# Order of small matmul tiles in a linear-attention block: row halves alternated, score tiles issued along diagonals

## The chip, the core and the metric

The kernel runs on one core of a Trainium2 chip. Its time is that of one execution on the device, in microseconds, for the whole program: loading the input and the weights, sixteen sequences, storing the output. Three executions were timed before the change.

## What is computed

The input x has shape (16, 512, 128): sixteen sequences of 512 tokens with 128 features. All data are fp32. The model is a block with two parts, each followed by a layer norm:

```
q, k, v = x @ Wq.T, x @ Wk.T, x @ Wv.T          # 16 heads of 8 features
phi_q, phi_k = elu(q) + 1, elu(k) + 1
A = phi_q @ phi_k.T inside a chunk, causal mask
num = A @ v + phi_q @ (sum of phi_k.T @ v over all earlier chunks)
den = A.sum(-1) + phi_q @ (sum of phi_k over all earlier chunks) + 1e-6
x = layernorm(x + (num / den) @ Wp.T + bp)
xr, xk = mixes of x with the token before it
x = layernorm(x + sigmoid(xr @ W_r.T) * (relu(xk @ W_k.T)**2 @ W_v.T))
```

The reference uses chunks of 128 tokens. The result does not depend on the size of a chunk, and the kernel uses chunks of 32.

## The kernel before

**Tiles.** A sequence is one unit n, 0 to 15. Its 512 tokens are TT = 4 tiles of E = 128 tokens, and each tile is NB = 4 chunks of C = 32 tokens; there are 16 chunks. The sixteen heads of 8 features are four groups g of four heads j. The features are permuted so that group g lies on partitions 32g to 32g+31, so each product over one group of heads is a product over 32 rows of the TensorE array.

**The attention products.** `scores` makes, for each tile t, chunk b and group g, the product of phi of k (32 rows, 32 columns, the stationary operand) with phi of q spread out by head j (32 rows, 128 columns, moving). The row part of the array is g, and the column part, which is also the partitions of the output, is b; the output goes to PSUM bank g of pA (banks 1 to 4). A unit has 64 such products, issued as two blocks of 32: `scores(n, (0, 1))` and `scores(n, (2, 3))`. VectorE masks them into A_sb. `within_chunks` multiplies A_sb with the values: all 128 rows, 32 columns at column part t, 36 moving columns. `across_chunks` adds to the same outputs the product of phi of q with the state of all chunks before: 64 rows (two head groups, the half k), 32 columns at column part t, 72 moving columns, into bank 3 + k (pAV). Chunk 0 has no state before it, so a half has 15 products. The kernel issues all 15 of half 0 and then all 15 of half 1, and the last one tells VectorE that pAV is complete (av_ps).

**The state.** For each unit TensorE makes the chunk states (line 527, pKV), VectorE masks them into kv (line 440), GpSimd adds them up along the chunks (lines 268 and 272) and the sync queue copies them to state_bd, where each half has its own place (line 185). The sync queue also spreads phi of q (q_by_j, line 193) and the values (v_blocks, line 177), and it loads x and stores the output.

**Order of work.** There is no planner. Each engine has one loop over i, and in it stands, by hand, the work of several units: unit i starts (transpose, q, k, v), unit i-1 gets phi and its transpose, unit i-2 has scores, within and across products, unit i-3 has the output projection, and units i-4 to i-6 have the second part. Waits on semaphores keep the order between engines, and the eight PSUM banks are shared over the iteration. Within one TensorE iteration the order is: kv products (527), the last product of the second part (539, 545), first score block (494), transpose of y (561), second score block (494), x transpose (575), output projection (586), v (597), r (606), within products of two groups (503), transpose of phi (621), within products (503), transpose of x1 (633), q and k (643), within products (503), across products (513), and then the next iteration's kv products.

A fp32 product on TensorE is recorded as two weight loads and two matmuls.

Of the kernel before, what the change touches and what calls it, by code (L numbers as in the profile page):

```python
# [10 lines left out]
def postln_block_kernel(nc, x, Wq, Wk, Wv, Wp, bp, W_r, W_k, W_v, mu_r, mu_k, out):  # L11
# [3 lines left out]
    B, T, E = x.shape  # L15
    H, D = 16, 8
    C = 32
    G = J = 4
    TT = T // E
    NB = E // C  # L20
# [8 lines left out]
    with ExitStack() as ctx:  # L29
        def sb(name, shape, dtype=F32):  # L30
            return ctx.enter_context(nc.sbuf_tensor(name, shape, dtype))
# [4 lines left out]
        def sem(name):  # L36
            return ctx.enter_context(nc.semaphore(name))
# [18 lines left out]
        phiT = sb("phiT", [E, 2, 2, T])  # L56
# [10 lines left out]
        state_bd = sb("state_bd", [E, 2, 2, NCH - 1, GV])  # L67
# [36 lines left out]
        pAV = banks[:, 3:5, 0:2 * NB * GV].rearrange("p k (b g n) -> p k b g n", g=2, b=NB)  # L104
# [16 lines left out]
        av_ps, kv_ps, yT_ps, wp_ps, x1T_ps = sem("av_ps"), sem("kv_ps"), sem("yT_ps"), sem("wp_ps"), sem("x1T_ps")  # L121
# [24 lines left out]
        def live(n):  # L146
            return 0 <= n < B
# [331 lines left out]
        def _(pe):  # L479
            mm = nc.tensor.matmul  # L480
# [6 lines left out]
            def scores(n, tiles_of):  # L487

                for t in tiles_of:
                    for b in range(NB):  # L490
                        tok = E * t + C * b
                        for g in range(G):
                            rows = slice(C * g, C * g + C)
                            last = mm(pA[C * b:C * b + C, g, J * C * t:J * C * t + J * C], phiT[rows, n % 2, 1, tok:tok + C],  # L494
                                      q_by_j[rows, n % 2, :, tok:tok + C], start=True, stop=True)
                return last

            def within_chunks(n, g, first):

                for j in range(J):  # L500
                    h = J * g + j
                    for t in range(TT):
                        mm(pAV[C * t:C * t + C, g // 2, :, g % 2, V1 * j:V1 * j + V1], A_sb[:, n % 2, g, t, j, :],  # L503
                           v_blocks[:, n % 2, t, 1:1 + NB, V1 * h:V1 * h + V1],
                           start=(first and j == 0), stop=False, skip_group_check=True)

            def across_chunks(n, k):
                rows = slice(2 * C * k, 2 * C * k + 2 * C)
                for b in range(NB):
                    for t in range(TT):  # L510
                        ch = NB * t + b
                        if ch > 0:
                            last = mm(pAV[C * t:C * t + C, k, b, :, :], phiT[rows, n % 2, 0, C * ch:C * ch + C],  # L513
                                      state_bd[rows, n % 2, :, ch - 1, :], start=False, stop=(b == NB - 1),
                                      skip_group_check=True)
                return last

            for i in range(B + 6):
                n = i - 2
                if live(n):  # L520
# [4 lines left out]
                    for t in range(TT):  # L525
                        for g in range(G):
                            last = mm(pKV[C * g:C * g + C, t // 2, t % 2, :, :], k_tok[:, t, C * g:C * g + C],  # L527
                                      v_blocks[:, n % 2, t, 0:NB, GV * g:GV * g + GV], start=True, stop=True)
                    last.then_inc(kv_ps, 1)
                n = i - 6  # L530
                if live(n):
# [6 lines left out]
                    for t in range(TT):  # L538
                        last = mm(pF[:, t, :], k_act[:, E * t:E * t + E], wT[:, WFV, :], start=True, stop=True)  # L539
                    last.then_inc(f_ps, 1)  # L540
                n = i - 5
# [4 lines left out]
                n = i - 2  # L546
                if live(n):
                    if n == 0:
                        pe.wait_ge(w_ready, 3)
                    pe.wait_ge(z_read, 2 * min(n + 2, B))  # L550
                    wait(pe, y_ready, n)
                    pe.wait_ge(q_in, J * DMA * (n + 1))
                    scores(n, (0, 1))
                n = i - 3
                if live(n):
# [4 lines left out]
                    for b in range(NB):  # L560
                        last = nc.tensor.transpose(pYT[:, b, :], y[:, b, :], ident[:, :])  # L561
                    last.then_inc(yT_ps, 1)
                n = i - 2
                if live(n):
                    scores(n, (2, 3)).then_inc(A_ps, 1)
                n = i
                if live(n):
# [6 lines left out]
                    for t in range(TT):  # L574
                        last = nc.tensor.transpose(pXT[:, E * t:E * t + E], x_sb[:, n % 2, t, :], ident[:, :])  # L575
# [4 lines left out]
                n = i - 3  # L580
                if live(n):
# [3 lines left out]
                    for t in range(TT):  # L585
                        last = mm(pWP[:, t, :], yT[:, t, :, :].rearrange("p b q -> p (b q)"), wT[:, WP, :], start=True, stop=True)  # L586
                    last.then_inc(wp_ps, 1)
                n = i
                if live(n):
# [6 lines left out]
                    for t in range(TT):  # L596
                        last = mm(pV[:, t, :], xT[:, n % 2, E * t:E * t + E], wT[:, WV, :], start=True, stop=True)  # L597
                    last.then_inc(v_ps, 1)
                n = i - 5
                if live(n):  # L600
# [4 lines left out]
                    for t in range(TT):  # L605
                        last = mm(pR[:, t, :], mixed[:, n % 2, MU_R, E * t:E * t + E], wT[:, WR, :], start=True, stop=True)  # L606
                    last.then_inc(r_ps, 1)
                n = i - 2
# [5 lines left out]
                n = i - 1  # L614
                if live(n):
# [4 lines left out]
                    for t in range(TT):  # L620
                        last = nc.tensor.transpose(pKT[:, t, :], phiT[:, n % 2, 1, E * t:E * t + E], ident[:, :])  # L621
                    last.then_inc(kT_ps, 1)
                n = i - 2
                if live(n):
                    within_chunks(n, 3, True)
                n = i - 4
                if live(n):
# [4 lines left out]
                    for t in range(TT):  # L632
                        last = nc.tensor.transpose(pX1T[:, E * t:E * t + E], x1[:, n % 2, t, :], ident[:, :])  # L633
                    last.then_inc(x1T_ps, 1)
                n = i
                if live(n):
# [5 lines left out]
                    for w in (WQ, WK):  # L642
                        last = mm(pZ[:, w, :], wT[:, w, :], xT[:, n % 2, :], start=True, stop=True)  # L643
# [4 lines left out]
                n = i - 2  # L648
                if live(n):
                    within_chunks(n, 2, False)  # L650
                    pe.wait_ge(state_in, G * DMA * (n + 1))
                    across_chunks(n, 0)
                    across_chunks(n, 1).then_inc(av_ps, 1)


_INS = ["L0_attn_x", "L0_attn_Wq", "L0_attn_Wk", "L0_attn_Wv", "L0_attn_Wp", "L0_attn_bp",
# [20 lines left out]
```

## Time and profile before

| | before |
|---|---|
| median of 3 runs | 270.03 us (269.18 to 271.45) |
| profiled execution | 270.34 us |
| its span, first to last instruction | 268.4 us |
| mean granted TensorE clock | 0.985 |
| TensorE matmul busy | 89% of the span |
| TensorE weight load busy | 66% |
| VectorE busy | 67% |
| ScalarE busy | 62% |
| GpSimd busy | 65% |
| DMA, mean | 86 GB/s |

The profile is of one execution. PE is the matmul side of TensorE and PEld its weight loads. A matmul record runs from the start of a pass to the modelled end of its results, so many records overlap, and the busy time of PE is the time in which at least one is open. The view of busy time by stretches gives for each engine the busy time and, after an x, how many instructions were open in the stretch. Where such a view is asked for one line and each stretch begins just before the first instruction of that line, the number after the x is the number that had started by the end of the stretch. "Issue" in a wait is time in which the engine waited for nothing that the profile shows.

### The profile page before, as it was taken

The numbers are of one execution on the slowest core, as the hardware profiler recorded it, in microseconds if no ns is written. First come the engines' busy times: TensorE is split into PE (matmuls) and PEld (weight loads), VectorE is DVE, ScalarE is ACT, GpSimd is POOL, SyncE is SP. The second block draws the span as 40 slices with busy tenths as digits, with TensorE's granted clock in tenths as the row PEclk, the third lists the DMA queues.
The fourth block names the chain that finished last, engine by engine and source line by source line (L and its number), as shares of the span: only waits on it lengthen the run. The fifth ranks groups of instructions, "written<-read, shape, count | busy, mean of one in ns | idle before, by whom it ended". The sixth has DMA issues, their size and how long they took to land.

```text
span 268.4 us, 14860 instructions
## 1 busy us (share of the span) xinstructions
PE 237.7 (89%) x6439; PEld 177.8 (66%) x6439; DVE 178.6 (67%) x472; ACT 166.1 (62%) x309; POOL 174.4 (65%) x286
## 2 busy tenths in 40 slices
PE   3688898999999999999999999999999998976530
PEld 3456776677776868687777767676877776765320
DVE  6523657684766778585858577775858589697440
ACT  3543343757375676859494946758594938377842
POOL 7124444564775757676877767566878777868682
PEclk9999999999999999999999999999999999999985
DMA  4342433423332242424242243424242322320112
GB/s 114 87 124 61 110 86 94 116 66 90 76 92 69 68 135 74 123 65 132 62 136 62 83 120 85 124 57 131 59 136 62 104 46 67 88 80 18 39 40 78
DMA packets 33760, 23.20 MB, mean 86 GB/s; under 512 B 4000, under 2 KB 29600, under 8 KB 33696
## 3 DMA queue, kind: packets, MB, share of 16 engines
q1 hardware_dynamic: 33696, 22.27, 30.6%
q8 instruction: 50, 0.82, 1.4%
q14 instruction: 14, 0.11, 0.2%
HBM read 4.72 MB, written 4.19 MB: 33 GB/s over the span
## 4 chain that ended last, share of the span: by engine, by line
PE 74%; POOL 10%; issue 4%; DMA 3%; DVE 3%; SPq 3%; ACT 2%; POOLq 0%; ACTq 0%; DVEq 0%
PE banks L494 11%; PE banks L643 10%; PE banks L503 8%; PE banks L597 6%; PE banks L527 6%; PE banks L513 5%; PE banks L539 5%; PE banks L586 4%; PE banks L545 4%; PE banks L606 4%; PE banks L575 3%; PE banks L621 3%; POOL rstd L235 3%; PE banks L561 3%; PE banks L633 3%
## 5 line engine op out<-in xcount | busy, mean ns | idle before, releaser
L268 POOL TENSOR_TENSOR state<-kv,state 128x36 f32<-128x36 f32 x48 | 26.9, 560 | 50.1 <-DVE kv L440 47.5
L387 DVE TENSOR_TENSOR A_sb<-banks,causal 128x512 f32<-128x512 f32 x64 | 39.7, 683 | 19.6 <-PE banks L494 19.6
L494 PE MATMUL banks<-q_by_j,phiT 32*32 32x128 f32 x2048 | 35.5, 279 | 3.7 <-issue 1.9
L494 PEld LDWEIGHTS banks<-q_by_j,phiT 32*32 32x32 f32 x2048 | 23.6, 103 | 20.6 <-issue 17.9
L235 POOL TENSOR_TENSOR rstd<-var_eps,minus_half 128x4 f32<-128x4 f32 x32 | 34.0, 1062 | 2.7
L503 PEld LDWEIGHTS banks<-v_blocks,A_sb 128*32 128x32 f32 x2048 | 22.5, 109 | 18.2 <-issue 15.7
L290 ACT ACTIVATE x<-z,shift,rstd 128x128 f32<-128x128 f32 x64 | 26.3, 483 | 9.9 <-POOL z L279 8.6
L394 DVE BATCH_NORM_STATS2 stats<-z 128x6 f32<-128x128 f32 x128 | 27.8, 280 | 5.6 <-POOL z L279 5.0
L503 PE MATMUL banks<-v_blocks,A_sb 128*32 128x36 f32 x2048 | 28.8, 200 | 2.0 <-issue 1.6
L643 PE MATMUL banks<-xT,wT 128*128 128x512 f32 x64 | 30.3, 596 | 0.0
L418 DVE SCALAR_TENSOR_TENSOR mixed<-x1T,one_minus_mu,mu_x 128x512 f32<-128x512 f32 x16 | 12.8, 797 | 25.6 <-ACT mu_x L368 25.6
L290 ACT ACTIVATE o_sb<-z,shift,rstd 128x128 f32<-128x128 f32 x64 | 26.3, 488 | 5.6 <-POOL shift L237 5.6
L272 POOL TENSOR_TENSOR state<-kv,state 128x144 f32<-128x144 f32 x48 | 27.2, 566 | 3.8
L251 POOL TENSOR_TENSOR xb<-x_sb,bias_row 128x512 f32<-128x512 f32 x16 | 20.5, 1283 | 7.4 <-DVE z L406 5.4
L279 POOL TENSOR_TENSOR z<-rk,x 128x512 f32<-128x512 f32 x16 | 21.2, 1325 | 2.4 <-DVE rk L457 2.4
L329 ACT ACTIVATE xT<-banks 128x512 f32<-128x512 f32 x16 | 9.6, 599 | 20.5 <-PE banks L575 20.5
L597 PE MATMUL banks<-wT,xT 128*128 128x128 f32 x128 | 18.9, 293 | 3.4 <-ACT xT L329 3.1
L322 ACT ACTIVATE yT<-banks 128x512 f32<-128x512 f32 x16 | 9.6, 597 | 19.4 <-PE banks L561 19.4
L450 DVE SCALAR_TENSOR_TENSOR phiT<-e_z,r_z 128x1024 f32<-128x1024 f32 x16 | 19.5, 1216 | 1.7 <-ACT e_z L303 1.7
L302 ACT ACTIVATE r_z<-banks 128x1024 f32<-128x1024 f32 x16 | 16.4, 1025 | 5.6 <-PE banks L643 5.6
L317 ACT ACTIVATE k_relu<-banks 128x512 f32<-128x512 f32 x16 | 9.6, 598 | 16.3 <-PE banks L545 16.3
L597 PEld LDWEIGHTS banks<-wT,xT 128*128 128x128 f32 x128 | 16.3, 199 | 4.9 <-issue 3.5
(65 smaller groups left out, 481.8 us busy)
## 6 DMA issues: line engine op xcount, KB each, us to landing
v_blocks<-v_blocks SPq DMA_DIRECT2D x64, 72.0 KB
state_bd<-state SPq DMA_DIRECT2D x64, 67.5 KB
x_sb<-in_L_attn_x SPq DMA_DIRECT2D x16, 256.0 KB, 3.2
q_by_j<-phiT SPq DMA_DIRECT2D x64, 64.0 KB, 1.9
out<-o_sb SPq DMA_DIRECT2D x16, 256.0 KB, 3.1
w_in<-in_L_attn_Wq SPq DMA_DIRECT2D x1, 64.0 KB, 2.6
w_in<-in_L_attn_Wk SPq DMA_DIRECT2D x1, 64.0 KB, 2.4
w_in<-in_L_attn_Wv SPq DMA_DIRECT2D x1, 64.0 KB, 2.2
```

Source lines behind the costliest of these rows:

```text
L235: nc.gpsimd.tensor_tensor(rstd[:, k, :], var_eps[:, k, :], minus_half[:, :], ALU.pow).then_inc(rstd_ready, 1)
L251: nc.gpsimd.tensor_tensor(xb[:, n % 2, :, :], x_sb[:, n % 2, :, :], bias_row[:, :].unsqueeze(1).broadcast_to([E, TT, E]), ALU.add).then_in ...
L268: nc.gpsimd.tensor_tensor(state[:, t, 0, :], kv[:, t - 1, 0, :], state[:, t - 1, 0, :], ALU.add).then_inc(state_ready, 1)
L272: nc.gpsimd.tensor_tensor(state[:, :, b, :], kv[:, :, b, :], state[:, :, b - 1, :], ALU.add).then_inc(state_ready, 1)
L279: nc.gpsimd.tensor_tensor(z2[:, n % 2, :, :], rk[:, :, :], x1[:, n % 2, :, :], ALU.add).then_inc(z2_ready, 1)
L290: last = nc.scalar.activation(dst[:, t, :], src[:, t, :], ACT.Identity, bias=shift[:, k, t:t + 1], scale=rstd[:, k, t:t + 1])
L387: nc.vector.tensor_tensor(A_sb[:, n % 2, g, :, :, :].rearrange("p t j q -> p (t j) q"), pA[:, g, :].rearrange("p (a q) -> p a q", q=C), ca ...
L394: nc.vector.bn_stats(stats[:, k, t, :], src[:, t, :]).then_inc(stats_ready, 1)
L494: last = mm(pA[C * b:C * b + C, g, J * C * t:J * C * t + J * C], phiT[rows, n % 2, 1, tok:tok + C], q_by_j[rows, n % 2, :, tok:tok + C], s ...
L503: mm(pAV[C * t:C * t + C, g // 2, :, g % 2, V1 * j:V1 * j + V1], A_sb[:, n % 2, g, t, j, :], v_blocks[:, n % 2, t, 1:1 + NB, V1 * h:V1 * h ...
L597: last = mm(pV[:, t, :], xT[:, n % 2, E * t:E * t + E], wT[:, WV, :], start=True, stop=True)
L643: last = mm(pZ[:, w, :], wT[:, w, :], xT[:, n % 2, :], start=True, stop=True)
```

## The change

`across_chunks` loses its parameter k. The loop over the halves becomes the innermost one, so the products of half 0 and half 1 for the same chunk follow each other. The single call carries the increment of av_ps on its last product, as the second call did. `scores` keeps its set of products: for a tile t it now takes s from 0 to 3 and g from 0 to 3 and the chunk b = (g + s) mod 4, so that products that follow each other within one s differ in row part and in column part. Before, four products in a row had the same column part. No other line changes.

```
             def scores(n, tiles_of):
                 for t in tiles_of:
-                    for b in range(NB):
-                        tok = E * t + C * b
+                    for s in range(NB):
                         for g in range(G):
+                            b = (g + s) % NB
+                            tok = E * t + C * b
                             rows = slice(C * g, C * g + C)
                             last = mm(pA[C * b:C * b + C, g, ...], phiT[rows, n % 2, 1, tok:tok + C],
                                       q_by_j[rows, n % 2, :, tok:tok + C], start=True, stop=True)
...
-            def across_chunks(n, k):
-                rows = slice(2 * C * k, 2 * C * k + 2 * C)
+            def across_chunks(n):
                 for b in range(NB):
                     for t in range(TT):
                         ch = NB * t + b
-                        if ch > 0:
-                            last = mm(pAV[C * t:C * t + C, k, b, :, :], phiT[rows, n % 2, 0, C * ch:C * ch + C],
-                                      state_bd[rows, n % 2, :, ch - 1, :], start=False, stop=(b == NB - 1),
-                                      skip_group_check=True)
+                        for k in range(2):
+                            rows = slice(2 * C * k, 2 * C * k + 2 * C)
+                            if ch > 0:
+                                last = mm(pAV[C * t:C * t + C, k, b, :, :], phiT[rows, n % 2, 0, C * ch:C * ch + C],
+                                          state_bd[rows, n % 2, :, ch - 1, :], start=False, stop=(b == NB - 1),
+                                          skip_group_check=True)
                 return last
...
-                    across_chunks(n, 0)
-                    across_chunks(n, 1).then_inc(av_ps, 1)
+                    across_chunks(n).then_inc(av_ps, 1)
```

## Rows read from the trace of the kernel before

**Rows 1.** The page, part 1: busy us (share of span), instructions.
```profile
PE 237.7 (89%) x6439; PEld 177.8 (66%) x6439; DVE 178.6 (67%) x472; ACT 166.1 (62%) x309; POOL 174.4 (65%) x286
```

**Rows 2.** Busy time by stretch: length, busy (instructions) per engine, clock, DMA.
```profile
120.00:134.40 14.40, 14.40 (x404) 10.84 (x402) 10.64 (x30) 10.17 (x20) 10.65 (x17) 1.00 0.37 100
```

**Rows 3.** Waits of PE, 110 to 220 us: total us, times, longest.
```profile
PE banks L494 <- issue: 0.7, 2, 0.6
PE banks L503 <- issue: 0.5, 1, 0.5
```

**Rows 4.** Timeline of PE: start us, length us.
```profile
138.91 1.03 PE L513 MATMUL banks<-state_bd,phiT 64*32 64x72 f32 x60
139.87 1.19 PE L527 MATMUL banks<-v_blocks,k_tok 128*32 128x144 f32 x32
...
144.52 1.07 PE L494 MATMUL banks<-q_by_j,phiT 32*32 32x128 f32 x64
```

**Rows 5.** Busy time by stretch, L513 alone: PE, PEld, clock, DMA.
```profile
138.90:138.99 0.09, 0.08 (x4) 0.08 (x8) 1.00 0.16 23
138.90:139.00 0.10, 0.09 (x5) 0.09 (x9) 1.00 0.14 20
138.90:139.12 0.22, 0.21 (x12) 0.21 (x16) 1.00 0.06 9
138.90:139.13 0.23, 0.22 (x14) 0.22 (x18) 1.00 0.06 9
138.90:139.20 0.30, 0.29 (x19) 0.29 (x23) 1.00 0.13 31
138.90:139.30 0.40, 0.39 (x30) 0.39 (x37) 1.00 0.22 61
138.90:139.70 0.80, 0.79 (x59) 0.79 (x60) 1.00 0.50 134
138.90:139.74 0.84, 0.83 (x60) 0.83 (x60) 1.00 0.51 138
```

**Rows 6.** The same view, L494 alone, second score block.
```profile
144.50:144.63 0.13, 0.11 (x16) 0.11 (x29) 1.00 0.08 9
144.50:144.76 0.26, 0.24 (x32) 0.24 (x33) 1.00 0.07 9
144.50:144.83 0.33, 0.31 (x32) 0.24 (x33) 1.00 0.07 9
144.50:144.84 0.34, 0.32 (x33) 0.24 (x33) 1.00 0.07 8
144.50:145.10 0.60, 0.58 (x44) 0.49 (x51) 1.00 0.05 9
144.50:145.20 0.70, 0.68 (x56) 0.59 (x63) 1.00 0.05 7
```

**Rows 7.** The same view, L503 alone, the block before L513.
```profile
138.50:138.70 0.20, 0.19 (x21) 0.19 (x24) 1.00 0.00 0
138.50:138.80 0.30, 0.29 (x32) 0.29 (x32) 1.00 0.00 0
```

**Rows 8.** Instructions of one line: ns min/median/max, first and last start.
```profile
L513 PE MATMUL banks<-state_bd,phiT x60: 222/223/247, 138.9 to 139.7; 64*32 64x72 f32 x60
...
L494 PE MATMUL banks<-q_by_j,phiT x64: 264/268/292, 144.5 to 145.3; 32*32 32x128 f32 x64
```

**Rows 9.** Timeline of PE, blocks behind a DMA wait.
```profile
41.68 1.06 PE L494 MATMUL banks<-q_by_j,phiT 32*32 32x128 f32 x64 [1.00 <-DMA q_by_j<-phiT]
...
225.63 1.03 PE L513 MATMUL banks<-state_bd,phiT 64*32 64x72 f32 x60 [0.92 <-DMA state_bd<-state]
```

**Rows 10.** Timeline of PE, a pause inside a score block.
```profile
175.59 0.70 PE L494 MATMUL banks<-q_by_j,phiT 32*32 32x128 f32 x35 [0.55 <-issue]
```

**Rows 11.** The page, part 3: DMA queue, packets, MB, share.
```profile
q8 instruction: 50, 0.82, 1.4%
```

**Rows 12.** Timeline of DVE behind the across block.
```profile
139.97 0.22 DVE L425 TENSOR_SCALAR den<-banks 128x64 f32<-128x64 f32 x1 [1.12 <-PE banks L513]
```

## The prediction

> **What bounds the kernel now.** I read the page's first parts, then busy time by period, then TensorE's waits, then the order of its blocks, and at last the starts inside single blocks. TensorE is busy for 89% of the span [rows 1]. In a settled iteration (14.4 us) it is busy for all of it at a granted clock of 1.00, while DVE, ACT and POOL each have under 10.7 us of work [rows 2]. Between 110 and 220 us the only waits on its record are three pauses called issue, 1.2 us in all [rows 3]; none is for data. So the settled time is the sum of TensorE's blocks, and a block that gets shorter shortens the iteration, as long as the other engines keep up: they have over 3 us to spare in each. A fp32 product shows as two matmul records, each with its weight load, so I speak of passes: 60 in an across block, L513 (15 products in each half), and 64 in each of the two score blocks, L494 [rows 4].
>
> **The across block, as it is.** It starts at 138.91 and the next block at 139.87 [rows 4]. Passes start in fours: the fifth between 138.99 and 139.00, the 13th between 139.12 and 139.13 [rows 5]. Four column tiles run side by side, each free again after half of that distance, about 62.5 ns; only the first gap is longer, 80 to 90 ns from 138.91 to the fifth, and I take 87. Near 139.20 the rate rises: from 19 to 30 between 139.20 and 139.30. That is the second row half, which begins while the first is still running. Then it falls again, to 29 passes in the 0.40 us up to 139.70. The 60th starts by 139.74, the 59th before 139.70; I take 0.80 us from the first start to the last. So only about a quarter of the block has both halves at work, because all 15 products of the upper half stand in the queue ahead of the lower ones.
>
> **What alternation does.** It removes no instruction, adds none, and moves no DMA or wait: the one increment still hangs on the last product. With k innermost, eight tiles (two halves, four columns) take work from the start. Two things can then limit the block.
> - The tiles. 60 passes over eight tiles are eight rounds: 87 + 6 x 62.5 = 0.46 us from first to last start. Saved: 0.80 - 0.46 = 0.34 us. That is the best end.
> - The supply of instructions. The score block shows it, because there sixteen tiles are in play and tiles cannot be the limit for long. 16 passes have started by 144.63 and 32 by 144.76, with 33 loads by then; the 33rd only between 144.83 and 144.84; later 12 per 0.1 us, 44 to 56 [rows 6]. So 32 passes and their 32 loads are in flight, and further ones get in as earlier ones complete, at 8.3 ns a pass. The L503 block runs at 11 or 12 per 0.1 us too, with a shape that streams only 36 columns, 21 to 32 [rows 7]: the rate of 8.3 ns does not come from the shape. In the across block a pass takes 247 ns (the first) or 223 ns to complete [rows 8]. The 33rd pass can follow the first's completion at 0.247 + 0.027 = 0.274 us after the block's start, the 34th the completion of the second one, (0.087 + 0.223) + 0.027 = 0.337 us, where 0.027 is what the score block shows between a completion and the next start (first start 144.52 [rows 4], 0.292 to complete [rows 8], 33rd start by 144.84 [rows 6]). From 0.345 us the 18th to 30th product come at 16.7 ns each: 0.345 + 12 x 0.0167 = 0.545 us, and the second pass of the last one 0.0875 us later: 0.63 us. Saved: 0.80 - 0.63 = 0.17 us.
>
> I take 0.17, since the supply is seen in two other blocks and lies above the tile limit. The far end on the bad side is that both halves get in each other's way; that is a rival below. The gap of 0.15 us between the last start and L527 [rows 4, 5] stays: it was there with a full queue, and by my sum the across block's instructions are in by 0.56 us, so at 0.78 us 0.22 / 0.00417 = 53 instructions of L527 have arrived.
>
> **The scores.** The edit only permutes the sixteen (row, column) tiles within a 128-token tile. Before, four neighbours share a column and differ in row, and every fourth step changes both. Each tile comes back after sixteen products in both orders, and each still writes its own bank and partitions. The first sixteen start in about 0.1 us, 6.7 ns each, across both kinds of step [rows 6], and L513's first four, which differ in column alone, start within 0.09 us [rows 5]. The rest is bounded by completion and supply, which do not ask for the tile. I put the change at zero. Ends: if the second sixteen products ran like the first, a score block would be 64 x 6.7 ns, 0.43 us, with one 0.05 us gap 0.48 us instead of 0.80; on the other side I allow one more gap of 0.027 us (above) in each of 32 blocks, 0.9 us.
>
> **Which iterations pay.** Sixteen across blocks, 16 x 0.17 = 2.8 us at most. In iteration two TensorE waits before the scores at 41.68 for the q_by_j DMA [rows 9], which the across block just before does not release: minus one. The wait for state_bd at 225.63 [rows 9] is fed by L527 through DVE and POOL, thus by earlier across blocks, so it shifts with them and costs nothing. Then the pauses called issue, as the 0.55 us before 175.59, within a block, where nothing of the program is waited for [rows 10]. The page has an instruction queue that moved 0.82 MB in 50 packets [rows 11], and in the 110 us of [rows 3], 7.6 iterations, there are three such pauses, so about six in sixteen iterations. I read them as refills of the instruction stream. A refill that is underway during the across block does not get faster with it. The across block and the 64 instructions before it are 184 of some 806 in an iteration [rows 2]; 6 x 184 / 806 = 1.4, so up to two iterations give their gain back. Left are 13: 13 x 0.173 = 2.25 us.
>
> Next in line where TensorE arrives earlier: DVE's den, which waits 1.12 us for the block already, and what follows it [rows 12]. All follow the block, so they move with it.
>
> **Sum.** The profiled execution took 270.34 us (span 268.4 and 1.9 around it). 270.34 - 2.25 = 268.1. That execution lies 0.3 us over the median of the runs, 270.03, so against the median I say 267.8 us, 0.8% less.
>
> **A rule beside the rows.** The Trainium skill, "TensorEngine Tiling (Array Packing)", section Tiling Modes, counts eight tiles in the 64x32 mode and lets tiles work independently. By that rule alone the block would be tile limited and the time that of the first rival. The trace agrees as far as both halves overlap near 139.25, and no row shows eight at work for a whole block.
>
> **Rivals.**
> - *Eight tiles at full rate.* The 0.46 us block: 13 x 0.34 = 4.4 us, 265.6 us. For it: the half-to-half overlap runs at 11 in 0.1 us without slowing. Against it: no block in the trace sustains more than 12 per 0.1 us after its first 32, and this needs 16. Chance 0.17.
> - *The gain is given back.* More refills fall into the shorter stretch, or another cap on starts. Result 269.6 to 270.3 us. For it: the pauses are there already, 0.4 us each on average [rows 3], which is the gain of two iterations. Against: the number of instructions is the same and most iterations show no pause. The Trainium skill, "TensorE: Matmul & The Clock Gate", in the section on 56 ns against 53.3 ns, states that start to start never drops below about 25 ns; by it the block could not get shorter at all. The trace differs: 60 starts in 0.80 us are 13 ns each. Chance 0.19.
> - *The halves exclude each other: slower.* Both halves of a column tile write the same partitions, in banks 3 and 4. If alternating made them take turns, the block would need 15 rounds of four, 15 x 62.5 = 0.94 us, and with the 87 ns of a first round each time, 1.3 us: 0.14 to 0.50 us more, 272.2 to 278 us. The point: it decides as soon as one half's load or pass must wait for the other's end. The overlap now in the block (11 starts in 0.1 us against 6 or 7 before) speaks against it. Chance 0.06.
> - *The diagonals pay.* Score blocks with all neighbours differing in row and column go on at the first half's pace: 0.32 us x 29 = 9.3 us, 258.5 us with the across gain. Nothing in the counts of starts points to a column conflict. Chance 0.06.
>
> **Numbers.** The forecast has 0.52. What a measurement can tell from no change is about 1%, 2.7 us. Faster by more than 1% (below 267.3): the first and last rival, and a quarter of the forecast's own spread (refills shift by several tenths, the supply estimate by 0.03 us a block): 0.17 + 0.06 + 0.13 = 0.36. Slower by more than 1%: most of the third, 0.04. The rest, 0.60, is within 1%. The range reaches to the first rival and up to no gain: 265.2 to 270.2.
>
> **What would show it.** In the new trace: 60 starts of the across block in 0.63 us (0.46 for the first rival, 0.94 or more for the third); passes 17 to 32 begun within 0.27 us of the first; the score blocks at 0.80 us; the settled iteration at 14.2 us; the gap to L527 unchanged. I am wrong if the across block is not shorter, or if it is shorter and the pauses called issue grow by as much.

## The result and the profile after

| | before | after |
|---|---|---|
| median, 20 runs each | 270.12 us | 268.77 us |
| ratio to before, 95% interval | | 0.9945 (0.9922 to 0.9968) |
| the same in a second measurement, with the experiments e9 and e10 | 271.29 us (17 runs) | 269.76 us (12 runs), ratio of these medians 0.9944 |
| profiled execution / its span | 270.34 / 268.4 us | 270.03 / 267.8 us |
| settled iteration, mean of three | 14.40 us | 14.22 us |

The change makes the kernel faster by 1.5 us (0.9 to 2.1 us) in the first measurement, and the medians of all runs of the second one give 1.5 us again. The ratio on record for the second measurement, 0.9876 (0.9834 to 0.9918), is not used here, because it sets seven of the twelve runs of the changed kernel aside as slow for lying over 1.5% above a single run of 265.38 us, although their granted clock (0.975 to 0.989) is about that of the 17 runs before (0.978 to 0.990). The means of all twelve and all 17 runs give 0.9938, with about 0.0045 to either side. The forecast of 2.25 us is a ratio of 0.9917: just outside the interval of the first measurement, and within that of the second.

The two profiled executions alone would have said 0.3 us, which is why their blocks and not their spans are compared here. The across block of a settled iteration, as counts of passes that have started, the view of [rows 5] for the changed kernel (its across product is line 516):

```profile
140.16:140.29 0.13, 0.12 (x14) 0.12 (x21) 1.00 0.00 0
140.16:140.44 0.28, 0.27 (x32) 0.27 (x33) 1.00 0.09 20
140.16:140.45 0.29, 0.28 (x33) 0.28 (x34) 1.00 0.10 23
140.16:140.50 0.34, 0.33 (x33) 0.33 (x34) 1.00 0.14 38
140.16:140.60 0.44, 0.43 (x41) 0.43 (x44) 1.00 0.20 57
140.16:140.70 0.54, 0.53 (x52) 0.53 (x56) 1.00 0.27 73
140.16:140.79 0.63, 0.62 (x59) 0.62 (x60) 1.00 0.31 86
140.16:140.80 0.64, 0.63 (x60) 0.63 (x60) 1.00 0.31 88
```

The block begins at 140.17. 32 passes are out by 140.44, where the old order had 30 after 0.40 us [rows 5]. The 33rd starts just before 140.45, 0.27 us after the first. Then nothing until after 140.50, and then 11 passes per 0.1 us. The 60th starts between 140.79 and 140.80: 0.63 us after the first, in place of 0.80.

Around the block, the timeline of TensorE (start, length), against [rows 4]:

```profile
140.17 0.85 PE L516 MATMUL banks<-state_bd,phiT 64*32 64x72 f32 x60
140.95 0.82 PE L530 MATMUL banks<-v_blocks,k_tok 128*32 128x144 f32 x20
```

The kv block follows 0.78 us after the across block's start, where it was 0.96 us [rows 4]. The gap behind the last start is still 0.15 us. The second score block, the view of [rows 6], line 495:

```profile
145.59:145.72 0.13, 0.12 (x16) 0.12 (x30) 1.00 0.07 9
145.59:145.85 0.26, 0.25 (x32) 0.24 (x33) 1.00 0.08 9
145.59:145.91 0.32, 0.31 (x32) 0.24 (x33) 1.00 0.08 9
145.59:145.93 0.34, 0.33 (x33) 0.25 (x34) 1.00 0.07 8
145.59:146.18 0.59, 0.58 (x44) 0.49 (x51) 1.00 0.07 8
145.59:146.28 0.69, 0.68 (x56) 0.59 (x63) 1.00 0.06 7
```

The same counts at the same distances: 16, 32, a stop of 0.08 us, 44 and 56. The diagonal order changed nothing here. A whole iteration, from one across block to the next, against [rows 2], and the chance to see what else became busier:

```profile
125.93:140.17 14.24, 14.24 (x411) 10.67 (x403) 10.63 (x29) 10.19 (x20) 10.67 (x18) 1.00 0.37 100
```

TensorE is still busy all the time, and the other engines have the same work and 3.5 us to spare. It stayed the bound of a settled iteration.

The groups of matmuls over the whole run (busy us, mean ns of one, idle before), first before and then after:

```profile
L513 PE MATMUL banks<-state_bd,phiT 64*32 64x72 f32 x960 | 16.4, 226 | 0.9 <-DMA state_bd<-state 0.9
```

```profile
L516 PE MATMUL banks<-state_bd,phiT 64*32 64x72 f32 x960 | 13.8, 229 | 0.9 <-DMA state_bd<-state 0.6 <-issue 0.2
```

2.6 us of busy time went, 3 ns a pass came. Sixteen blocks shorter by 0.17 to 0.18 us are 2.8 us, so the size of what was taken is not in doubt. What reaches the end is the question for the experiments.

### The profile page after: what moved, and what is told of

Its sections match the earlier page's. It is cut to its first block, busy times and chain, and to the rows that moved or that the text cites. A ratio compares the mean times of both kernels' runs of the same rounds, so it can differ in the third digit from the quotient of the medians.

```text
span 267.8 us, 14860 instructions
## 1 busy us (share of the span) xinstructions
PE 236.6 (88%) x6439; PEld 175.5 (66%) x6439; DVE 179.2 (67%) x472; ACT 166.0 (62%) x309; POOL 175.3 (65%) x286
## 4 chain that ended last, share of the span: by engine, by line
PE 69%; POOL 11%; DMA 5%; SPq 4%; issue 4%; DVE 3%; ACT 2%; POOLq 0%; ACTq 0%; DVEq 0%
PE banks L495 10%; PE banks L646 9%; PE banks L504 7%; PE banks L600 6%; PE banks L530 6%; PE banks L542 5%; PE banks L589 4%; PE banks L516 4%; PE banks L609 4%; PE banks L548 4%; SPq L185 3%; PE banks L578 3%; POOL rstd L235 3%; PE banks L564 3%; PE banks L624 3%
## 5 line engine op out<-in xcount | busy, mean ns | idle before, releaser
L235 POOL TENSOR_TENSOR rstd<-var_eps,minus_half 128x4 f32<-128x4 f32 x32 | 34.7, 1086 | 2.7
L646 PE MATMUL banks<-xT,wT 128*128 128x512 f32 x64 | 31.4, 614 | 0.0
L530 PE MATMUL banks<-v_blocks,k_tok 128*32 128x144 f32 x512 | 19.2, 289 | 0.1
```

Source lines behind the costliest of these rows:

```text
L235: nc.gpsimd.tensor_tensor(rstd[:, k, :], var_eps[:, k, :], minus_half[:, :], ALU.pow).then_inc(rstd_ready, 1)
```

## The experiments

In each, the ratio is against the kernel before on the same chip, as recorded; the medians are of all runs.

**The two halves of the change, e1 and e2.** First the across products alternate and the scores stay as they were; then the other way round.

```
e1: the changed across_chunks, and in scores
    for b in range(NB):
        tok = E * t + C * b
        for g in range(G):
e2: the old across_chunks(n, 0), across_chunks(n, 1), and in scores
    for s in range(NB):
        for g in range(G):
            b = (g + s) % NB
```

> Only the across products alternate the halves; the scores keep the old order. Theory (supply of instructions limits the new across block, the diagonals do nothing): across block 0.63 us from first to last start, score blocks 0.80 us, time like the changed kernel, ratio to before 0.993 to 0.997. Rival (the gain comes from the diagonals, or the diagonals cost some of it): the ratio would be 1.000, or below 0.990.

> Only the score tiles go along diagonals; the across products keep one half after the other. Theory: score blocks 0.80 us, across block 0.80 us, time as before, ratio 1.000 within 0.003. Rival (order of the tiles matters): score blocks differ from 0.80 us by more than 0.02 us and the ratio by 32 times that, 0.6 us or 0.002 for each 0.02 us.

e1: 269.31 us against 272.0, ratio 0.9887 (0.9836 to 0.9938). From first to last start its across block is 0.63 us, and a score block 0.80 us. e2: 271.2 us, ratio 0.9986 (0.9950 to 1.0021). Its blocks, in the timeline of TensorE:

```profile
135.37 1.07 PE L495 MATMUL banks<-q_by_j,phiT 32*32 32x128 f32 x64
136.37 0.66 PE L576 MATMUL banks<-ident,x_sb 128*128 128x128 f32 x4
...
144.17 1.03 PE L514 MATMUL banks<-state_bd,phiT 64*32 64x72 f32 x60
145.13 1.19 PE L528 MATMUL banks<-v_blocks,k_tok 128*32 128x144 f32 x32
```

and that of e1:

```profile
138.68 0.85 PE L515 MATMUL banks<-state_bd,phiT 64*32 64x72 f32 x60
139.46 1.19 PE L529 MATMUL banks<-v_blocks,k_tok 128*32 128x144 f32 x32
```

In e2 the score block lasts 1.00 us to the start of the next block, as before (144.52 [rows 4] to 145.52), and across to kv is 0.96 us. In e1 across to kv is 0.78 us. So the alternation makes the whole difference in the blocks, and the diagonals none. The ratio of e1 is a miss: it lies below the 0.993 that I expected as the lower edge, and even below the 0.990 of the rival in which the diagonals cost something. Its interval reaches 0.9938 and so overlaps that of the full change (0.9922 to 0.9968), and e2, which has the diagonals alone, shows no cost of theirs. I take the difference for noise; with six runs of e1 it is not settled.

**What limits the new block, e6 and e7.** One of the two head groups is left out of each across product, so that half of its contribution is missing. 36 columns move in place of 72. Each kernel ran once, so only the starts inside the block are read here, not the time.

```
-    mm(pAV[C * t:C * t + C, k, b, :, :], ..., state_bd[rows, n % 2, :, ch - 1, :], ...)
+    mm(pAV[C * t:C * t + C, k, b, 0, :], ..., state_bd[rows, n % 2, 0, ch - 1, :], ...)
```

> The kernel before with only one of the two head groups as moving operand of each across product: 36 columns in place of 72, so half of the across contribution is missing. Theory: the old order is tile limited, a tile is free after 32.5 ns in place of 62.5, which is about the supply's 8.3 ns a pass for four tiles; the across block falls from 0.805 to about 0.58 us. Rival (weight loads or a fixed time per product limit it): it stays above 0.70 us.

> The changed kernel with the same 36 columns. Theory (limited by what is in flight and by supply, not by tiles): only the completion of the first passes comes 0.03 us earlier, block 0.57 to 0.60 us in place of 0.628; the 33rd pass starts at 0.24 us after the first in place of 0.27. Rival (eight tiles limit the new block): it falls by half of the tiles' time, 0.21 us or more, to 0.42 us or less.

Counts of started passes in an across block of the narrow kernel in the old order (e6), which begins just before 140.46:

```profile
140.45:140.72 0.27, 0.26 (x33) 0.26 (x34) 1.00 0.09 28
140.45:140.74 0.29, 0.28 (x34) 0.28 (x35) 1.00 0.10 34
140.45:141.00 0.55, 0.54 (x60) 0.54 (x60) 1.00 0.20 63
```

and in the new order (e7), which begins just before 139.03:

```profile
139.02:139.19 0.17, 0.16 (x31) 0.17 (x33) 1.00 0.01 0
139.02:139.20 0.18, 0.17 (x32) 0.17 (x33) 1.00 0.01 0
139.02:139.26 0.24, 0.23 (x32) 0.23 (x33) 1.00 0.01 2
139.02:139.27 0.25, 0.24 (x32) 0.24 (x33) 1.00 0.02 4
139.02:139.56 0.54, 0.53 (x59) 0.54 (x60) 1.00 0.45 47
139.02:139.57 0.55, 0.54 (x60) 0.55 (x60) 1.00 0.44 47
```

With half the columns both orders need the same 0.54 us. The old order lost 0.26 us, to 0.04 us below the 0.58 us that I expected, and is no longer limited by its four tiles. The new one lost 0.09 us, not the 0.21 us or more of the tile theory. The picture inside is the expected one: 32 passes are out at 0.17 us, and then there is no further start for 0.07 us. Waiting for a tile cannot explain this: even with 72 columns a tile was free again after 62.5 ns [rows 5], and here half as much moves. The durations of the passes in e7, ns min/median/max:

```profile
L516 PE MATMUL banks<-state_bd,phiT x60: 191/197/218, 139.0 to 139.6; 64*32 64x36 f32 x60
```

The first pass takes 218 ns in place of 247. The 33rd had not started 0.24 us after the first, and had by 139.28, 0.25 us after it; 218 + 27 = 245 ns is where it should. My number for the whole, 0.57 to 0.60 us, was too long by 0.03 us. Perhaps the second pass of a narrow product follows its first sooner than I took; the counts do not show it.

**How close the halves must alternate, e8.** The loop over k stands between b and t, so that the half changes after four column tiles.

```
     for b in range(NB):
-        for t in range(TT):
-            for k in range(2):
+        for k in range(2):
+            for t in range(TT):
                 ...
```

> The changed kernel with the halves alternating after four column tiles, not after each product (k between b and t). Theory: the queue holds sixteen products, so both halves are in work from the start in this order too, and the supply decides: 0.63 us, time as the changed kernel. Rival (direct neighbours must differ in their half): between 0.65 and 0.80 us.

Measured: 268.95 us against 269.79, ratio 0.9942 (0.9902 to 0.9982). The counts of its block, which begins just after 138.16:

```profile
138.16:138.43 0.27, 0.27 (x30) 0.27 (x32) 1.00 0.13 34
138.16:138.80 0.64, 0.64 (x59) 0.64 (x60) 1.00 0.38 106
138.16:138.81 0.65, 0.65 (x60) 0.65 (x60) 1.00 0.38 106
```

0.64 us in place of 0.63: 30 passes are out at 0.27 us, where the finer order has 32. It matters that both halves are within what can be in flight, and not that direct neighbours differ. The ratio is that of the change. No version that computes the full result is shown to be faster than the changed kernel.

**How much of the saving pays, e5.** The across products are left out (the attention lacks the earlier chunks), with the wait for state_in and the increment kept. `within_chunks` returns its last product for this.

```
-    within_chunks(n, 2, False)
+    last = within_chunks(n, 2, False)
     pe.wait_ge(state_in, G * DMA * (n + 1))
-    across_chunks(n).then_inc(av_ps, 1)
+    last.then_inc(av_ps, 1)
```

> The changed kernel without the across products at all: the contribution of earlier chunks is missing from the attention, the waits and the increment of av_ps stay (on the last within product). In the changed kernel this block and the two switches around it take 0.125 + 0.628 + 0.152 us from the last start before to the first start behind it; without it the two neighbours have the same shape and follow at about 0.01 us. So 0.89 us an iteration. Theory (a microsecond taken here pays in about 13 of 16 iterations): 11.6 us less than the changed kernel. If all sixteen pay: 14.3 us less. Rival (start and end and refills take back a third or more): 9.5 us less or smaller.

Measured: 256.29 us against 269.79, ratio 0.9487 (0.9440 to 0.9535). Against the 0.9945 of the changed kernel this is 0.0458, 12.4 us. The settled iteration fell from 14.22 to 13.37 us, 0.845 us, a little less than the 0.89 us that I had added up. 12.4 / 0.845 = 14.6 blocks' worth. The intervals of both ratios together (0.0053, 1.4 us) allow 13 to 16, so the prediction's thirteen is the lower edge, and e5 does not tell whether none or three of the sixteen fail to pay.

**Where it is lost, e9 to e11.** The same cut for ten units in the middle, or for the six at the edges, and beside them the changed kernel once more.

```
     ...
     pe.wait_ge(state_in, G * DMA * (n + 1))
+    if not 3 <= n <= 12:         # e9; in e10: if 3 <= n <= 12
+        last = across_chunks(n)
     last.then_inc(av_ps, 1)
```

> The changed kernel without the across products of units 3 to 12 (their contribution is missing), the other six units unchanged. In the trace of the kernel without any across product the settled iteration is 13.37 us, against 14.22 with them: 0.845 us each. Theory (every settled iteration pays in full, what is missing is lost at the start and the end): 10 x 0.845 = 8.5 us less than the changed kernel. Rival (refills of the instruction stream or other chains take back a share everywhere): 12.4 / 16 x 10 = 7.7 us less, or smaller.

> The changed kernel without the across products of units 0 to 2 and 13 to 15 (their contribution is missing). Theory (at the start and the end TensorE waits for DMAs in some units, so time taken from its blocks there does not pay): well below 6 x 0.845 = 5.1 us less than the changed kernel, about 12.4 - 8.5 = 3.9 us, and waits for q_by_j or state_bd that are longer than in the changed kernel. Rival (the edges pay like the middle): 4.6 us or more.

> The changed kernel itself, beside the two kernels above on the same chip, and as a second measurement of the change. By the first measurement the ratio to before is 0.9945; by the sum of the prediction (2.25 us) it would be 0.9917.

| | median | ratio to before | less than 0.9945 |
|---|---|---|---|
| e11, changed kernel | 269.76 us | 0.9944 by the medians | |
| e9, without units 3 to 12 | 261.62 us | 0.9623 (0.9583 to 0.9663) | 0.0322 (8.7 us) |
| e10, without units 0 to 2 and 13 to 15 | 266.68 us | 0.9816 (0.9775 to 0.9857) | 0.0129 (3.5 us) |

The differences carry about 1.3 us to either side, the root of the sum of two squared half-widths. The medians against that of e11 give 8.1 and 3.1 us. So the middle units give 8.1 to 8.7 us of a possible 8.45, and the edges 3.1 to 3.5 us of a possible 5.1. 8.7 and 3.5 us together are 12.2 us, and e5 had 12.4. A block at an edge pays 0.5 to 0.6 us where one in the middle pays 0.8 to 0.9. This fits both expectations, but it excludes neither rival: 7.7 us for e9 and 4.6 us for e10 lie within 1.3 us of what was measured. That the edges lose more than the middle is thus likely and not shown by the times alone.

The waits of TensorE in e10 between 14 and 50 us, total, times, longest:

```profile
PE banks L495 <- DMA q_by_j<-phiT: 1.9, 1, 1.9
PE banks L495 <- issue: 1.0, 1, 1.0
PE banks L601 <- ACT xT L329: 0.8, 1, 0.8
PE banks L495 <- DVE y L430: 0.7, 1, 0.7
```

and in the timeline of the changed kernel behind the first across block:

```profile
28.98 1.19 PE L530 MATMUL banks<-v_blocks,k_tok 128*32 128x144 f32 x32
31.77 1.06 PE L495 MATMUL banks<-q_by_j,phiT 32*32 32x128 f32 x64 [1.61 <-DMA q_by_j<-phiT]
```

In the first units TensorE arrives at the scores before the q_by_j DMA has landed and waits 1 to 2 us. What it saved in the block before goes into this wait, as long as the DMA does not start earlier too. The changed kernel has two such waits between 14 and 50 us (1.61 and 0.99 us). The kernel before has two as well, at 41.68 [rows 9] and behind its first across block:

```profile
29.46 0.82 PE L494 MATMUL banks<-q_by_j,phiT 32*32 32x128 f32 x41 [0.84 <-DMA q_by_j<-phiT]
```

Without the edge blocks, e10 also waits 0.7 us for y from DVE, which the trace of the changed kernel does not have. At the other end it is state_bd: 0.92 us before [rows 9], 0.3 us in the changed kernel, 1.3 us in two waits in e10.

**The refills, e3 and e4.** 128 instructions more ahead of everything, in both kernels.

```
     if n == 0:
         pe.wait_ge(pool_setup, IDENT_DONE)
+        for _ in range(32):
+            mm(pXT[0:C, 0:C], ident[0:C, 0:C], ident[0:C, 0:C], start=True, stop=True)
```

> The kernel before, with 32 additional 32x32 products at the start, while TensorE waits for x. They add 128 instructions to TensorE's stream and shift every later instruction by half of what one packet of the instruction queue holds (0.82 MB in 50 packets are 16 KB each, 256 instructions of 64 bytes by 12,878 instructions over 50 packets). Theory (refills of the instruction stream make the pauses called issue): the pauses move to other places and the time changes by up to 1.5 us either way against before. Rival (pauses are tied to work or DMA traffic): same places, time as before within 0.5 us.

> The changed kernel with the same 32 additional products at the start. Theory (part of the expected 2.8 us went into refills whose place is fixed by the count of instructions): against the shifted kernel before, the gain differs from the 1.5 us of the unshifted pair, anywhere between 1 and 3 us. Rival (the loss lies at the start and the end, at DMA waits): the gain of the shifted pair is 1.5 us again, ratios within 0.002 of the unshifted ones.

e3: 274.14 us against 272.0, ratio 1.0064 (1.0028 to 1.0099). e4: 272.65 us, ratio 1.0015 (0.9978 to 1.0052). So the pair differs by 0.0049, 1.3 us, close to the 1.5 us of the unshifted pair, but with 1.4 us to either side this excludes little. TensorE's waits from 50 to 220 us, first in the kernel before and then in e3:

```profile
PE banks L503 <- issue: 1.0, 2, 0.5
PE banks L494 <- issue: 0.9, 3, 0.6
```

```profile
PE banks L494 <- issue: 0.5, 1, 0.5
PE banks L503 <- issue: 0.2, 1, 0.2
```

The pauses went from 1.9 us in five to 0.7 us in two, with the work and the order unchanged, and to other places. Two executions of one program mostly share the places: the changed kernel and its repetition e11 have five pauses each in this stretch, and four of them stand in the same block with the same number of passes left. One is before the last pass of an across block, 0.16 us long in the first (shown further down) and 0.44 us in e11:

```profile
99.08 0.25 PE L516 MATMUL banks<-state_bd,phiT 64*32 64x72 f32 x1 [0.44 <-issue]
```

So the places depend on where an instruction stands in the stream, as a refill's would, and the length varies from one execution to the next. That they are refills is argued and not shown.

Over the whole execution the pauses did not shrink: they are 3.5 us before and 3.9 us in e3, where one of them splits the last across block:

```profile
237.32 0.92 PE L513 MATMUL banks<-state_bd,phiT 64*32 64x72 f32 x55
239.73 0.32 PE L513 MATMUL banks<-state_bd,phiT 64*32 64x72 f32 x5 [1.50 <-issue]
```

e4 has two such, of 1.36 and 2.00 us, in its last two across blocks. Beside this the start became longer, since the additional products do not fit before the first transpose: it begins at 5.13 us in e3 and at 3.86 us before. Both can make the shifted kernels slower, by 1.7 us in e3, a little more than the 1.5 us that I had allowed. The experiment does not give a price for the refills.

The same view of the changed kernel answers what the prediction would have taken as a sign of being wrong, pauses that grow by as much as the block shrinks:

```profile
PE banks L504 <- issue: 0.4, 2, 0.2
PE banks L495 <- issue: 0.4, 2, 0.2
PE banks L495 <- DMA q_by_j<-phiT: 0.3, 1, 0.3
PE banks L516 <- issue: 0.2, 1, 0.2
```

1.0 us in five pauses against 1.9 us in five: they did not grow.

## Why the prediction came out right, step by step

The blocks came out as forecast. The gain of the whole did so only in part: 1.5 us (0.9 to 2.1) in place of 2.25 us.

- **The bound.** Right. TensorE was busy throughout a settled iteration before and after, and a block shorter by 0.17 to 0.18 us made the iteration shorter by 0.18.
- **The across block.** Right to a hundredth: 0.63 us predicted and measured, with the 33rd pass at 0.27 us and then the pause. Eight tiles at full rate, the rival with 265.6 us, would have had 60 starts in 0.46 us, and e7 refutes it once more: with half the columns the block should have fallen by 0.21 us and fell by 0.09. One argument that the prediction held against it was too strong: it said that this rival needs 16 starts per 0.1 us, but 60 in 0.46 us are 13, hardly more than the 12 that the trace sustains. What tells the two apart is the stop behind the 32nd pass.
- **Supply.** Right in kind. The narrow kernel e7 shows both its parts: the stop after 32 passes until the first completes, and the steady rate after it, 12 starts per 0.1 us (43 by 139.40, 55 by 139.50). The changed block of 72 columns sustains 11, so 8.3 ns a pass is the best of the rates seen and not exactly that of every shape.
- **The gap to the next block** stayed 0.15 us, as said.
- **The scores.** Right at zero. The block is 0.80 us and e2's ratio includes 1. The rival with the diagonals is out.
- **The halves exclude each other** is out as well: 14 passes are out after 0.12 us, over both halves, and the block got shorter.
- **Which iterations pay.** The weak step. Thirteen was a sum of one wait and two refills. For whole blocks left out, e5 gives 14.6 (13 to 16). For the change itself, 1.5 us / 0.173 is the worth of 9 blocks (5 to 12). The two readings do not quite meet, and no run shows why. One part that the prediction left out stands in the trace of before: TensorE waited for q_by_j twice in the first units, 0.84 and 1.00 us, and the prediction took off one. With both it would have been 12 x 0.173 = 2.1 us, the upper edge of what was measured. For the refills I took two. A case can be seen. In the changed kernel the stream stopped inside one across block, with one pass left:

```profile
97.03 0.83 PE L516 MATMUL banks<-state_bd,phiT 64*32 64x72 f32 x59
98.03 0.25 PE L516 MATMUL banks<-state_bd,phiT 64*32 64x72 f32 x1 [0.16 <-issue]
```

  That block took 1.0 us to its last start, and its saving and more is gone. In this trace and in that of e11 it is the only across block of sixteen with a pause in it.
- **The sum.** 2.25 us predicted, 1.5 us (0.9 to 2.1) measured, and 268.77 us in place of 267.8 us. Since the block and the settled iteration are right to a hundredth, the only term left that can be too large is the thirteen paying iterations; the measurement of the total is too coarse to say by how much. The rival in which the gain is given back in full is refuted: the interval of the ratio excludes 1.

## What to carry to other kernels

Small products on different tiles of the array overlap only if they are close in the queue, so interleave tiles that are independent before all work of one of them is queued; doing this every four products is as good as every one. Before counting on all tiles, find in the trace how many passes are in flight when the starts stop, and at what rate they go on: that is the floor, here 8 to 9 ns a pass, and once it is reached neither another tile order nor fewer columns help much. Take the size of a saving from the settled iteration, and count the units at the start and the end, where a DMA wait swallows it, for themselves.

## What the runs showed that I had not expected

- The floor can be seen as two events. After 32 passes and 32 or 33 loads nothing starts until the first pass completes plus 27 ns, in each of three shapes: 128 columns (0.292 us), 72 (0.247 us) and 36 (0.218 us).
- Two row halves that write the same output partitions, in two banks, ran side by side in the across block at a cost of 3 ns a pass (226 to 229 ns on average).
- The profiled executions of the change and of the kernel before differ by 0.3 us, their medians by 1.4 us, while the settled iteration differs by a clear 0.18 us. From the start of the first across block to that of the last it is 211.1 us before and 208.9 us after, 2.2 us less, close to the forecast; but the start of the program took 26.5 us up to the first across block before and 28.2 us after. Some of that is the first unit's four q and k passes, whose blocks took 1.7 us before and 2.8 us after to the next block.
- These starts differ from execution to execution and not with the order: in the unshifted kernels the first across block begins between 26.5 and 30.0 us. The two latest are e2 (29.96 us) and e6 (30.0 us), both with the old order, and in both the granted clock between 14 and 20 us was 0.72; in the traces of before, of the change, of e1, e7, e8, e9 and e11 it was 1.00 there. The stretch from the first to the last across block varies too, from 206.8 us (e8) to 211.4 us (e11) in kernels with the new order. In a kernel of sixteen short units one span says little about a small change.
